# Ranking of the tokens of a capacity mixture: in two other PSUM banks, and by VectorE in fourteen pieces inside the loop over sorted tiles

**Profiler page.** The page is one execution under the profiler, slowest core; times in us unless marked ns, Lnnn a source line. Parts: engine busy times, 40 slices in busy tenths (PEclk is TensorE's granted clock), DMA queues, the critical chain, the costliest instruction groups (busy, mean ns, idle before and its releaser), DMA issues. The chain is left out here.

```text
span 4222.4 us, 119937 instructions
## 1 busy us (share of the span) xinstructions
PE 3513.2 (83%) x44673; PEld 2457.0 (58%) x44674; DVE 2745.8 (65%) x6958; ACT 2380.1 (56%) x5931; POOL 2473.4 (59%) x2841
## 2 busy tenths in 40 slices
PE   8999959999999659698594899987679999787766
PEld 5666646666666547455363666664356666453444
DVE  6888856666666523476443788875778888663655
ACT  6777735555555334286121777764567777553633
POOL 6666656666666553475424666655456666755733
PEclk9999979999999879898697999998689999887968
DMA  2111010000000122101121111101011101000023
GB/s 69 37 32 37 27 66 5 7 10 10 5 7 2 48 64 75 51 18 43 53 74 52 47 32 37 37 22 48 2 38 32 37 32 37 2 2 6 2 82 94
DMA packets 90537, 145.81 MB, mean 35 GB/s; under 512 B 10112, under 2 KB 66816, under 8 KB 89664
## 3 DMA queue, kind: packets, MB, share of 16 engines
q1 hardware_dynamic: 79936, 119.72, 8.8%
q0 software_dynamic: 10240, 20.99, 1.6%
HBM read 109.61 MB, written 31.06 MB: 33 GB/s over the span
## 5 line engine op out<-in xcount | busy, mean ns | idle before, releaser
L2202 POOL TENSOR_TENSOR t_cross_E<-t_cross_E,t_cross_inverse 128x1028 f32<-128x1028 f32 x128 | 243.1, 1899 | 164.7 <-DVE t_cross_inverse L2475 164.7
L2202 POOL TENSOR_TENSOR e_cross_E<-e_cross_E,e_cross_inverse 128x1028 f32<-128x1028 f32 x128 | 243.1, 1900 | 160.7 <-DVE e_cross_inverse L2475 160.7
L2202 POOL TENSOR_TENSOR a_cross_E<-a_cross_E,a_cross_inverse 128x1028 f32<-128x1028 f32 x128 | 243.1, 1900 | 156.9 <-DVE a_cross_inverse L2475 156.9
L3011 PE MATMUL l_psum<-l_ffn_w,l_hidden 128*128 128x128 f32 x1536 | 218.1, 285 | 32.2 <-POOL l_hidden L2884 32.1
L3011 PEld LDWEIGHTS l_psum<-l_ffn_w,l_hidden 128*128 128x128 f32 x1536 | 190.7, 192 | 70.5 <-POOL l_hidden L2884 43.6
L3004 PE MATMUL l_psum<-l_hT,l_ffn_w 128*128 128x512 f32 x384 | 204.4, 635 | 0.9 <-ACT l_hT L3068 0.9
L2463 DVE TENSOR_REDUCE t_cross_negtop<-t_cross_psum 128x2 f32<-128x514 f32 x256 | 165.4, 688 | 49.5 <-PE t_cross_psum L2277 48.0
L2463 DVE TENSOR_REDUCE e_cross_negtop<-e_cross_psum 128x2 f32<-128x514 f32 x256 | 165.2, 687 | 43.3 <-PE e_cross_psum L2272 40.9
L2463 DVE TENSOR_REDUCE a_cross_negtop<-a_cross_psum 128x2 f32<-128x514 f32 x256 | 165.1, 687 | 40.6 <-PE a_cross_psum L2272 38.5
L2884 POOL TENSOR_TENSOR l_hidden<-l_hidden,l_less 128x512 f32<-128x512 f32 x96 | 122.0, 1293 | 94.0 <-ACT l_hidden L3092 94.0
L3165 DVE TENSOR_TENSOR inner<-l_psum,inner 128x512 f32<-128x512 f32 x48 | 33.2, 691 | 212.1 <-PE l_psum L2996 212.1
(11 more groups left out here) (755 smaller groups left out, 11750.3 us busy)
## 6 DMA issues: line engine op xcount, KB each, us to landing
a_cross_context<-context SPq DMA_DIRECT2D x32, 546.0 KB, 3.5
e_cross_context<-context SPq DMA_DIRECT2D x32, 546.0 KB, 3.5
t_cross_context<-context SPq DMA_DIRECT2D x32, 546.0 KB, 3.5
u_moe_weights<-pack_u_moe SPq DMA_DIRECT2D x1, 5633.0 KB
slots<-l_blank SPq DMA_DIRECT2D x6, 832.0 KB, 12.1
a_moe_x_slots<-slots SPq DMA_DIRECT2D x26, 192.0 KB
slots<-a_moe_y_slots SPq DMA_DIRECT2D x26, 192.0 KB
c_moe_x_slots<-slots SPq DMA_DIRECT2D x26, 192.0 KB
```

Of the source, the lines that this page charges most:

```text
L2202: pool.tensor_tensor(E[:, n % N], E[:, n % N], spread(inverse[:, n % 4], SK, 2), ALU.mult).then_inc(s_unit, 1)
L3011: last = pe.matmul(psum[:, D_BANK, t * P:(t + 1) * P], hidden[:, f, t * P:(t + 1) * P], c.ffn((NF + f) * P), start=(f == 0 and t == 0), st ...
```

**Timings so far.**

| | value |
|---|---|
| median of three runs | 4225.03 us (4223.93 to 4225.69) |
| profiled execution, its own time | 4224.2 us |
| span of its trace, first to last instruction | 4222.4 us |
| busy over the span | TensorE 83%, VectorE 65%, GpSimd 59%, ScalarE 56% |
| mean granted clock of TensorE | 0.918 of full speed |
| 2050 to 2066 us (16 us) | TensorE 0.00 us busy, VectorE 11.73, ScalarE 0.23, GpSimd 1.96 |
| 2188 to 2260 us (72 us, tile loop) | TensorE 70.49 us busy, VectorE 35.19, granted clock 1.00 |

**Reference program.**

```python
def _L1_ffn_ref(x, w_g, c_fc, c_proj):
    ...
    logits = xt @ w_g
    top_v, top_i = jax.lax.top_k(logits, TOP_K)
    ...
    probs = jax.nn.softmax(full, axis=-1)
    exp_mask = jax.nn.one_hot(top_i, N_EXP, dtype=jnp.int32)
    exp_mask = jnp.transpose(exp_mask, (1, 0, 2))
    exp_rank = jnp.cumsum(exp_mask.reshape(TOP_K * T, N_EXP), axis=0) - 1
    exp_rank = exp_rank.reshape(TOP_K, T, N_EXP)
    exp_mask = exp_mask * (exp_rank < cap).astype(jnp.int32)
    ...
    exp_weights = exp_mask.astype(x.dtype) * probs[None]
    ...
    h = jax.nn.gelu(jnp.einsum('ecd,edf->ecf', exp_batches, c_fc), approximate=False)
    exp_out = jnp.einsum('ecf,efd->ecd', h, c_proj)
    out = cb_weight.reshape(T, N_EXP * cap) @ exp_out.reshape(N_EXP * cap, d)
    return out.reshape(B, C, d)
```

**Change tried.** The four rank matmuls write banks 3 and 4, which the tile loop of this mixture does not use. The ranking becomes a function of a choice (0 or 1) and a piece (0 to 6): piece 0 copies the counts, pieces 1 to 5 are the five doubling steps of the running sum, piece 6 adds, compares with the capacity and corrects the weights. VectorE calls one piece behind `hidden_out` in each of the tiles 2 to 15. TensorE no longer waits for the ranking.

```diff
--- before.py
+++ after.py
@@ -1353,7 +1353,8 @@
     XT_BANK, U_BANK, HT_BANK, D_BANK = 0, 1, 5, 6
 
 
-    LOGIT_BANK, COUNT_BANK, RANK_BANK = 2, 4, 6
+    LOGIT_BANK, COUNT_BANK, RANK_BANK = 2, 4, 3
+    RANKING = 7
     PART = CHUNKS // 2
     affine = kind != "gelu"
     ident = core.const("ident")
@@ -1394,7 +1395,7 @@
         s_x_turn, s_x, s_up, s_open, s_hid = sc.sem("x_turn"), sc.sem("x"), sc.sem("up"), sc.sem("open"), sc.sem("hid")
         s_raw, s_turn, s_hT, s_down, s_y, s_comb = (sc.sem("raw"), sc.sem("turn"), sc.sem("hT"), sc.sem("down"),
                                                     sc.sem("y"), sc.sem("comb"))
-        s_base, s_chosen = sc.sem("base"), sc.sem("chosen")
+        s_base = sc.sem("base")
         order = spread(core.const("experts"), HALF, 1)
         flat = lambda a: a.rearrange("p t e -> p (t e)")
         of = lambda g: slice(g * HALF, (g + 1) * HALF)
@@ -1554,7 +1555,6 @@
                 last.then_inc(s_shared_down, 1)
 
             pe.wait_ge(s_owner, 2)
-            pe.wait_ge(s_chosen, 1)
             owners = [pe.alloc_register(f"{name}_pe_owner{n}") for n in range(2 * LOT)]
             up_of = w("up")[:, 0:E * width].rearrange("p (e c) -> p e c", e=E)
             down_of = w("down")[:, 0:E * nf * P].rearrange("p (e c) -> p e c", e=E)
@@ -1795,28 +1795,32 @@
                 link(dve.tensor_scalar(ex[:], r[:], 1.0, None, ALU.add))
                 link(dve.reciprocal(part[:, 0], ex[:]))
                 tt(part[:, 1], part[:, 0], r[:], ALU.mult)
-            if choice == "capacity":
-                dve.wait_ge(s_rank, 1)
-                ranks = [psum[:, RANK_BANK + k, n * 256:(n + 1) * 256].rearrange("p (t e) -> p t e", e=E)
-                         for k in range(2) for n in range(2)]
-                for mine, rank, out in ((0, rank1, one), (1, rank2, two)):
+
+            def ranking(mine, piece):
+
+
+                rank_of = lambda k, n: psum[:, RANK_BANK + k, n * 256:(n + 1) * 256].rearrange("p (t e) -> p t e", e=E)
+                rank, out = ((rank1, one), (rank2, two))[mine]
+                if piece == 0:
+                    dve.wait_ge(s_rank, 1)
                     link(dve.memset(tot[:, 0:1], 0.0))
-                    link(dve.tensor_copy(tot[:, 1:TILES], ranks[2 * mine + 1][:, 0:TILES - 1]))
-                    a, b, step = tot, tot_b, 1
-                    while step < TILES:
-                        link(dve.tensor_copy(b[:, 0:step], a[:, 0:step]))
-                        tt(b[:, step:TILES], a[:, step:TILES], a[:, 0:TILES - step], ALU.add)
-                        a, b, step = b, a, 2 * step
-                    tt(rank[:], a[:], ranks[2 * mine], ALU.add)
+                    link(dve.tensor_copy(tot[:, 1:TILES], rank_of(mine, 1)[:, 0:TILES - 1]))
+                elif piece <= 5:
+                    step = 1 << piece - 1
+                    a, b = (tot, tot_b) if piece % 2 else (tot_b, tot)
+                    link(dve.tensor_copy(b[:, 0:step], a[:, 0:step]))
+                    tt(b[:, step:TILES], a[:, step:TILES], a[:, 0:TILES - step], ALU.add)
+                else:
+                    tt(rank[:], tot_b[:], rank_of(mine, 0), ALU.add)
                     if mine == 0:
-                        tt(cand[:, 0], a[:, TILES - 1], ranks[1][:, TILES - 1], ALU.add)
+                        tt(cand[:, 0], tot_b[:, TILES - 1], rank_of(0, 1)[:, TILES - 1], ALU.add)
                     else:
                         tt(rank[:], rank[:], spread(cand[:, 0], TILES, 1), ALU.add)
                     link(dve.tensor_scalar(t8[:], rank[:], float(capacity), None, ALU.is_le))
                     tt(out[:], out[:], t8[:], ALU.mult)
                     link(dve.tensor_reduce(v1[:], out[:], AX.X, ALU.add))
                     tt(part[:, mine], part[:, mine], v1[:], ALU.mult)
-            dve.engine_nop().then_inc(s_chosen, 1)
+
             if base is not None:
                 dve.tensor_tensor(X[:], X[:], base[:], ALU.add).then_inc(s_base, 1)
                 dve.wait_ge(s_base, 1)
@@ -1907,6 +1911,8 @@
                     load_owners(i // LOT + 1)
                 if kind == "gelu":
                     hidden_out(i)
+                if choice == "capacity" and 0 <= i - 2 < 2 * RANKING:
+                    ranking(*divmod(i - 2, RANKING))
                 if i >= 3 * TRIPLES + 6 and taken < HALF * K:
                     combine(taken)
                     taken += 1
```

**Estimate beforehand.** The prediction took VectorE's ranking to set the pace ahead of the tiles, and TensorE in the later loop. First transpose 9.99 us earlier, less 0.7 us lost in the loop, gave 9.3 us less: 4215.7 us, range 4213.2 to 4218.8 us.

**Effect.** New time over old: 0.9982, so close to no change.

The changed kernel takes 4220.32 us, median of 20 runs (4213.85 to 4224.07); the kernel before, run beside it, takes 4226.99 us, median of 20 runs (4218.45 to 4234.42). The ratio is 0.9982, 95% interval 0.9975 to 0.9988: faster by 0.18%, which is 7.6 us of 4227 (interval 5.1 to 10.6 us); the two medians differ by 6.67 us. The span of the changed kernel's trace is 4218.7 us.

What follows compares the result with a forecast made beforehand.

Steps and rivals of the forecast that it cites:

- what ends the wait once the ranking is gone: At the first sorted tile: the first load ends the wait, first transpose at 2056.25 us, 9.99 us earlier.
- what the pieces cost in the loop: In the tile loop: short pieces fit VectorE's idle 1.36 us, the last of each choice does not; 0.7 us lost.
- the base of the sum: Whole time of the kernel before, from which the 9.3 us were taken off: 4225.03 us.
- The chance of 0.73 for more than 0.2%: Whole time: under the bound of 4216.6 us, chance 0.73; within 0.2% 0.24, slower 0.03.
- The strongest way to a slower kernel: In the tile loop: every piece delays its tile fully, 13.4 us outweigh 9.99 us, giving 4228.4 us; slower 0.03.
- The opposite rival: At the tile loop, set up for an experiment: slack hides VectorE's late copy, stage 257.3 to 258.0 us; no chance given.

**Why the time came out as it did.**

**The main cause.** The changed kernel is faster because TensorE's first sorted tile no longer waits for VectorE's ranking, but for the first load of sorted rows. From the start of that load to the first transpose it took 12.39 us before and 2.49 us after, 9.90 us less. With the new banks alone, and the wait kept, it took 12.75 us and the whole time did not move (ratio 0.9999, interval 0.9989 to 1.0008). With the whole ranking still ahead of the loop, and only the wait taken away, it took 2.44 us: it is the wait. From the first load to the next stage, the change is worth 8.51 us, 0.20% of 4227 us; the whole time fell by 0.18% (interval 0.12% to 0.25%). The two agree within the interval, so the runs show no loss elsewhere.

**Right: what ends the wait once the ranking is gone.** The prediction put the first transpose 2.4 us behind the load, by the first mixture of the same program, where no ranking stands ahead, and so 9.99 us earlier. It was 2.49 us, and 9.90 us earlier. The Trainium skill, in "DMA: Bandwidth & Descriptors", section "Anatomy of one DMA", fits a transfer started by GpSimd with about 2.0 us and the bytes over 436 GB/s; for the 192 KB of this load that would make an estimate of 2.45 us, and though SyncE starts this one, the trace comes out near it with 2.49 us.

**Right in kind, too small in size: what the pieces cost in the loop.** The prediction said that pieces of one or two operations fit into VectorE's idle time of 1.36 us in a tile, and that the last piece of each choice does not; it took 0.7 us for both. The twelve short pieces cost next to nothing (0.06 us at one tile). The two last ones cost 0.39 and 0.59 us net, 0.98 us. Cut in three each, they cost at most 0.06 us at any tile, and without any ranking the steps were gone as well. The error of this term is 0.3 us.

**Not foreseen: 0.66 us at the 43rd tile.** In the changed kernel VectorE starts a copy there 0.77 us after the transposes that it copies are done. The step was there in each of the four kernels without the wait (0.43 to 0.87 us), also where VectorE did no ranking at all, and in neither of the two with it. What causes it was not tried and stays open.

**Wrong: the predicted time and its range.** The sum was 9.3 us less, the stage gave 8.51, and the runs 7.6 us by their ratio (5.1 to 10.6): as a difference the forecast lies inside the interval. As a time it does not: 4215.7 us was forecast, 4213.2 to 4218.8 us as the range, and 4220.32 us measured. The step that failed is the base of the sum, 4225.03 us, the median of three runs within 1.8 us of each other. In 20 runs the same kernel took 4218.45 to 4234.42 us, with a median of 4226.99 us, and in 25 others 4219.04 to 4231.85 us, with a median of 4227.35 us. From a base of 4226.99 us the same sum gives 4217.7 us, and the same range 4215.2 to 4220.8 us, which holds the measured time. Of the 4.6 us between forecast and measurement, 2.0 are the base (4226.99 - 4225.03) and 0.8 the stage (9.3 - 8.51); the other 1.8, by which the two medians differ by less than the stage (8.51 and 6.67 us), lie within the uncertainty of the comparison. The 0.8 of the stage is mostly the loop: the sum took off 0.7 us for it, and it lost 1.71, the two last pieces and the 43rd tile above all. It was luck that 0.39 us came back ahead of the first result copy, where TensorE's clock rose sooner in the trace after than in the one before; the sum had no such term. The chance of 0.73 for more than 0.2% was too high: the gain in the stage lies just at that bound, 0.20%.

**Where the spread shows.** The first load of sorted rows started at 2053.85 us in the trace before and at 2060.01 us in the one after, 6.16 us later; of the 8.51 us of the stage the two spans show only 3.7 (4222.4 and 4218.7 us). It need not be the change: with the banks alone changed, and the same work ahead of it, the load started at 2063.85 us in an execution of 4240.49 us, the slowest of ten, and the ten together leave at most 3.4 us (0.08%) for a delay that the new banks bring. In the three other kernels it started between 2054.20 and 2058.61 us. Part of the spread goes with TensorE's clock in the self attention ahead. From its first weight load to its last that took 176.3 us in the kernel before, where the granted clock was 1.00 over the first 10 us, 178.8 us in the changed one, with 0.67, and 180.1 us with the banks alone, with 0.50. What moves the clock there, and what makes up the rest, was not tried.

**The rivals.** The strongest way to a slower kernel was that each piece delays its tile by its full length, 13.4 us in all. That fell: the whole ranking in the loop cost some 1.3 us, the difference of the stage to that of the kernel without it (258.96 and 257.69 us). The opposite rival, that the removal of the wait alone would do and the pieces are not needed, stays open. With the ranking still whole ahead of VectorE's first copy, the stage of the one trace took 262.85 us: TensorE waited 2.47 us for VectorE behind its first tiles, its granted clock was 0.58 over the 3.6 us behind that wait, and about half of the gain was lost. But the ten runs of that kernel had a median of 4218.29 us, 2.0 us under the changed kernel, and gained 6.3 to 14.4 us over the kernel before, more than the 4.6 us of that stage. So they do not show that the pieces gain anything over taking away the wait.

**What to carry to other kernels.**

A wait ahead of a loop is priced by what ends it once its present cause is gone: find the next event in the trace, here a load that had started 12.4 us before, and take the distance to the first consumer from a place in the same program where nothing else stands ahead. Work moved into a loop that another engine paces cost next to nothing here where each single piece fitted into the idle time of one round; look at the longest piece, not at the sum. A change of 0.2% is read from the stretch that it touches, from an event that it does not move, and then held against many whole times, as a single trace can carry a place of the clock's rise or fall that other executions do not share. A range for the whole time has to hold the spread of the kernel before as well, which three runs do not show.

**What had not been expected of the hardware.**

A short wait can cost TensorE twice, as one trace shows. With the ranking ahead of VectorE's first copy, TensorE waited 2.47 us after some 7 us of work; the granted clock, which had risen, was 0.58 over the 3.6 us behind the wait, and a down pass took 2.07 us there instead of 1.09. The whole times of that kernel's ten runs do not show this loss.

Two programs that do the same work up to the first sorted load, the kernel before and the one with the new banks alone, reached it 10.0 us apart after some 2.06 ms, the second in the slowest of its ten runs, and 25 runs of the kernel before spread over 12.8 us.
